# Products without a reader in TensorE's waits: at the fronts' heads, at the head of attention and in the mixture's lists

## The chip, the cores and the metric

One core of one Trainium2 chip runs the whole program. The metric is the device time of one execution in microseconds (us), as the median of several runs. TensorE is called PE in the profile, VectorE DVE, ScalarE ACT, GpSimd POOL and SyncE SP; SPq and ACTq are transfers issued by SP and ACT.

## The reference, cut to what matters

The input x is (2, 2048, 256), so 4096 rows of 256. The reference is three residual blocks in a row:

```python
x = x + 0.5 * ffn(layernorm(x))                 # f1
x = x + attn_and_moe(layernorm(x))              # m
x = x + 0.5 * ffn(layernorm(x))                 # f2
```

```python
# ffn: 16 experts, each picks the 512 rows with the highest sigmoid gate
scores = sigmoid(h @ gate_w.T); topk_score, topk_ids = top_k(scores.T, 512)
eo = silu(h[topk_ids] @ gw.T + gb) * (h[topk_ids] @ up_w.T + up_b)
eo = eo @ down_w.T + down_b                     # times the score, added to the picked rows
shared = (silu(h @ sh_gate.T) * (h @ sh_up.T)) @ sh_down.T
# attn_and_moe: rmsnorm, q k v g projections, rotary, phi = elu + 1, a running state
# S = S + k v, Z = Z + k per chunk of 64 rows, g * (q S) / (q Z), output projection;
# then 8 experts of hidden width 1024, two per row, at most 1280 rows each, in order of row
```

## The kernel before, in words

Everything is float32. A product that needs nearly full precision is made of three (`product`, lines 146 to 151): both operands are split into a high and a low part of type fp32r, and high by high, high by low and low by high are summed. A product of whole float32 operands, as those on line 1670 with `zeros` (also the transposes, which take `ident`), goes to TensorE as it stands.

The program has three blocks and each has a head in which TensorE has little to do.

**A front** (`ffn_front`, tags f1s and f2s) works on 8 groups of 512 rows. SP loads the rows, DVE takes their statistics (line 563), POOL the root (line 336), ACT normalises them (`norm`, line 505, four activations for a group), PE transposes them (`turn(g)`, line 381, 8 transposes), ACT rounds the transposed group to its high part (`high_part`, line 511), DVE subtracts for the low part (line 571), and PE multiplies with the gate's weights (`score(g)`, line 393, 8 products). PE's order is turn(0), turn(1), score(0), turn(2), score(1) and so on; ACT's is norm(0), norm(1), high_part(0), norm(2), high_part(1), norm(3), high_part(2), and from group 4 on also one slice of the shared expert's weights, for which it waits for their transfer (`w_in`). Before turn(0) PE waits for `ident` and for the first normalised group. After that the front runs the shared expert and finds the lists of its 16 experts; then `run_experts` runs them.

**Attention** (`attention`, tag ma) works on 32 tiles of 128 rows in rounds. `rounds` (line 1553 on) gives each engine, in each round n, the steps of several tiles at different lags: for PE turn_a (lag 2, line 1700), project_qk (lag 3, line 1717 and `product`), project_vg (lag 3), chunks (lag 5, line 1727), turn_q (lag 6), numerators (lag 7), turn_o, project_o (lag 8), score (lag 9). Before the rounds PE waits for `set_up`, clears the two state tiles with products of `zeros` (line 1670), and waits for five constants' transfers (`const_in`); its first step then waits for ACT's first normalised tile (`ma_a`, line 1823). The tile `ps_vg` is first written in earnest by project_vg(0).

**The mixture** (`run_experts` with `planes`, tag me) begins with the lists: DVE picks the two experts of each row and marks them in `sel_b` (line 889), PE sums the marks with a triangle and with ones (lines 862 and 863, bf16, 256 columns), DVE works out positions and writes one-hot planes (`moved`, `hot`, lines 762 and 767), PE multiplies those (`products`, line 772, 32 products of 40 columns), DVE writes the ids (line 782), POOL gathers the rows (line 1064), PE transposes them (`turn(0, i)`, line 1133), DVE splits them (lines 1304 and 1308), and PE begins the experts' products (`into`). The rest of the lists is made beside the first experts.

All engines run their instructions in order, and PE has one queue: what is put ahead of a wait is executed before what stands behind it.

Of the kernel before, what the change touches and what calls it, by code (L numbers as in the profile page):

```python
# [15 lines left out]
P = 128  # L16
# [11 lines left out]
BATCH, SEQ, D = 2, 2048, 256  # L28
# [30 lines left out]
class Scope(ExitStack):  # L59

    left = []
# [84 lines left out]
def product(pe, out, left, right, first, last):  # L146

    (lh, ll), (rh, rl) = left, right
    pe.matmul(out, lh, rh, start=first, stop=False, skip_group_check=True)  # L149
    pe.matmul(out, lh, rl, start=False, stop=False, skip_group_check=True)  # L150
    return pe.matmul(out, ll, rh, start=False, stop=last, skip_group_check=True)  # L151

def as_f32(ap):
# [36 lines left out]
def ffn_front(nc, tag, x_in, gate_w, shared_w, expert_w, consts, h_rows, acc_out, ids, first, last):  # L191
# [18 lines left out]
    with Scope(nc, tag) as s:  # L210
        ident, raw = first.ident, first.raw
# [18 lines left out]
        out = s.sb("out", [P, 2, GT, D])  # L230
# [16 lines left out]
        ps_down = s.ps("down", (P, GT, D))  # L247
# [124 lines left out]
        def _(pe):  # L372
            pe.wait_ge(ident_in, 16)

            def turn(g):
                pe.wait_ge(h_done, g + 1)
                if g >= 2:
                    pe.wait_ge(lo_done, g - 1)
                for k in range(K):
                    for t in range(GT):  # L380
                        ins = pe.transpose(turned[g % 2][:, k * GC + t * P:k * GC + (t + 1) * P],
                                           h_ring[g % H_RING][:, t, k * P:(k + 1) * P], ident[:])
                ins.then_inc(turn_done, 1)

            def score(g):

                if g == 0:
                    pe.wait_ge(gz_lo_done, 1)
                pe.wait_ge(lo_done, g + 1)
                at = slice(GZ_AT - E * g, GZ_AT - E * g + P)  # L390
                for k in range(K):
                    for a, b in ((gz_hi, ht_hi), (gz_hi, ht_lo), (gz_lo, ht_hi), (gz_lo, ht_lo)):
                        ins = pe.matmul(ps_wide[:], a[:, k, at], b[:, g, k, :], start=(g == 0 and k == 0 and a is gz_hi
                                                                                      and b is ht_hi),
                                        stop=(g == G - 1 and k == K - 1 and a is gz_lo and b is ht_lo),
                                        skip_group_check=True)
                ins.then_inc(score_done, 1)
# [8 lines left out]
            def into(n):  # L406

                g, f = n // F_T, n % F_T
                if g == 0:
                    pe.wait_ge(w_lo_done, f + 1)  # L410
                if n >= 2:
                    pe.wait_ge(act_f_done, n - 1)
                for j, ps in enumerate((ps_gate, ps_up)):
                    for k in range(K):
                        w0 = (j * K + k) * P
                        last = product(pe, ps[:, n % 2], [w[:, f, w0:w0 + P] for w in (w_hi, w_lo)],
                                       [a[:, g, k, :] for a in (ht_hi, ht_lo)], k == 0, k == K - 1)
                    last.then_inc((gate_done, into_done)[j], 1)
                    if j == 0:
                        count(n, 0)  # L420

            def down(n):
                g, f = n // F_T, n % F_T
                wait_low(pe, n)
                if f == 0 and g:
                    pe.wait_ge(out_done, g)
                for t in range(GT):
                    last = product(pe, ps_down[:, t, :],
                                   [a[:, n % A_RING, t * P:(t + 1) * P] for a in (act_hi, act_lo)],
                                   [w[:, f, 2 * K * P:] for w in (w_hi, w_lo)],  # L430
                                   f == 0 and t % 2 == 0, f == F_T - 1)
                    if t == 0:
                        count(n + LAG, 1)
                last.then_inc(down_done, 1)
# [7 lines left out]
            def offset(i):  # L442

                pe.wait_ge(sums_done, i + 1)
                if i == 0:
                    pe.matmul(ps_count[:, 4:5], same[:], sums[:, 0:1], start=True, stop=False, skip_group_check=True)
                    ins = pe.matmul(ps_count[:, 4:5], before[:], sums[:, 1:2], start=False, stop=True, skip_group_check=True)
                else:
                    ins = pe.matmul(ps_count[:, 5:6], before[:], sums[:, 2:3], start=True, stop=True)
                ins.then_inc(offset_done, 1)  # L450
# [8 lines left out]
            def slots(n, half):  # L459

                if half == 0:
                    pe.wait_ge(moved_done, n + 1)
                    pe.wait_ge(hot_done, n + 1)
                for x in range(T * half, T * half + T):
                    ins = pe.matmul(ps_slots[n][:, half], hot[n][:, :, :, x].rearrange("p f l -> p (f l)"),
                                    moved[n][:, :, :, x], start=(x == 0), stop=(x % T == T - 1),
                                    skip_group_check=True)
                if half:
                    ins.then_inc(slots_done, 1)

            last = {STEPS: lambda: slots(1, 0), STEPS + 1: lambda: slots(1, 1)}
            extra = {LISTS + 1: [lambda: offset(0)], LISTS + 2: [lambda: offset(1)], LISTS + 3: [turn_positions],
                     LISTS + 9: [lambda: slots(0, 0)], LISTS + 10: [lambda: slots(0, 1)]}
            for g in range(G + 1):
                if g < G:
                    turn(g)
                if g:
                    score(g - 1)
# [319 lines left out]
class Lists:  # L798
# [55 lines left out]
        act.wait_ge(self.gate_asked, 1)  # L854
        act.activation(self.ratio[:], self.ratio[:], ACT.Exp).then_inc(self.gate_ready, 1)

    def tensor(self, pe):
        pe.wait_ge(self.ident_in, 16)
        flat = self.sel_b[:].rearrange("p e t -> p (e t)")
        pe.wait_ge(self.tri_done, 2)  # L860
        pe.wait_ge(self.sel_done, 1)
        pe.matmul(self.ps_before.rearrange("p e t -> p (e t)"), self.tri[:], flat, start=True, stop=True)
        pe.matmul(self.ps_total.rearrange("p e t -> p (e t)"), self.ones[:], flat, start=True, stop=True
                  ).then_inc(self.prefix_done, 1)
        pe.wait_ge(self.moved_done, 1)
        pe.wait_ge(self.hot_done, 1)
        self.planes.products(pe, self.ps_slots, 0, T).then_inc(self.slots_done, 1)
        pe.wait_ge(self.placed, 1)

    def vector_planes(self, dve):  # L870
# [61 lines left out]
def run_experts(nc, tag, E, NT, gated, w_dram, bias_dram, down_bias, consts, h_rows, acc,  # L932
# [18 lines left out]
    ident, raw, rows, raw_in, rows_in, acc_stored = first.for_experts()  # L951
# [5 lines left out]
    with Scope(nc, tag) as s:  # L957
# [8 lines left out]
        out = s.sb("out", [P, 2, NT, D])  # L966
# [5 lines left out]
        ps_down = s.ps("down", (P, NT, D))  # L972
# [6 lines left out]
        if planes:  # L979
# [3 lines left out]
            lists = Lists(s, E, NT, planes, *list_parts, w_dram, consts, h_rows, gather_ids, scatter_ids, lists_first,  # L983
                          *by_expert, second_slots)
# [139 lines left out]
        def _(pe):  # L1124
# [12 lines left out]
            def down(e, st):  # L1137
                f, c = at_step(e, st)
                t0, t1 = chunks(e)[c]
                pe.wait_ge(act_done, e * S + (st + 1 + ACT0))  # L1140
                if f == 0:
                    pe.wait_ge(read_out, e * C + min(c, C - 1) + 1)
                    if last_chunk(e, c):
                        pe.wait_ge(read_out, e * C + READ0 + 1)
                for t in range(t0, t1):
                    at = slice((t - t0) * P, (t - t0 + 1) * P)
                    last = product(pe, ps_down[:, sum_at(e, c, t), :], [a[:, st % A_RING, at] for a in (act_hi, act_lo)],
                                   [w[:, f, IN * K * P:] for w in (w_hi, w_lo)],
                                   f == 0 and (t % 2 == 0 or last_chunk(e, c)), f == F_T - 1)
                    if last_chunk(e, c) and f == F_T - 1:  # L1150
                        last.then_inc(tail_summed, 1)
                if not (last_chunk(e, c) and f == F_T - 1):
                    last.then_inc(down_done, 1)
# [36 lines left out]
            pe.sem_inc(landed, 2)  # L1190
            pe.sem_inc(read_out, READ0)
            if planes:
                lists.tensor(pe)
            for i in range(2):
                turn(0, i)
            for st in range(LAG):
# [270 lines left out]
def attention(nc, tag, x_in, acc, w, consts, norm2, cst, rb, logits, h_rows, spare, last):  # L1467
# [14 lines left out]
    with Scope(nc, tag) as s:  # L1482
        ident, mask = s.sb("ident", [P, P]), s.sb("mask", [P, PW])
# [7 lines left out]
        zeros, square = s.sb("zeros", [P, D]), s.sb("square", [P, D])  # L1491
# [24 lines left out]
        ps_qk, ps_vg = s.ps("ps_qk"), s.ps("ps_vg")  # L1516
# [149 lines left out]
        def _(pe):  # L1666
            pe.wait_ge(set_up, 1)
            for u in range(2):

                pe.matmul(ps_state[u][:].rearrange("p k c -> p (k c)"), zeros[:, 0:P], zeros[:, 0:K * PW], start=True, stop=False,  # L1670
                          skip_group_check=True)
            pe.wait_ge(const_in, 16 * N_CONST)

            def turn_x2(r):
# [467 lines left out]
```

## Time and profile before

| | us |
|---|---|
| median of 3 runs | 2326.55 (2320.1 to 2326.57) |
| the profiled execution, whole | 2322.24 |
| its span | 2320.4 |
| PE busy | 2185.2, 94% |
| DVE busy | 1667.7, 72% |
| ACT busy | 896.4, 39% |
| POOL busy | 877.5, 38% |
| mean granted clock of TensorE | 0.963 of full speed |

The busy times are those of the one profiled execution. A granted clock of 1.00 is 2.4 GHz and 0.50 is 1.2 GHz. All times within the program are counted from the start of the span. Front 1 takes the span from 0 on, attention begins near 774, the mixture near 1012, front 2 near 1539.

### The profile page before, as it was taken

To read this page: it belongs to the slowest core of one execution; us is meant where nothing else is said; L and a number is where in the kernel's file an instruction comes from. 1 tells how busy PE (TensorE), PEld (TensorE's weight loads), DVE (VectorE), ACT (ScalarE), POOL (GpSimd) and SP (SyncE) were. 2 spreads that over 40 slices of the span, in tenths; PEclk is the share of its full clock that TensorE was granted. 3 is DMA by queue.
4 is the path that set the end of the run, shared out by engine and by line. 5 is a ranking of instruction groups with operands and counts; after the bars stand their busy time and mean duration, and the time that the engine had idled before them with its cause. 6 is when DMAs were issued, how large, how long until landed. Compare 5 with 4: busy or idle time off the path is not lost. (4 is left out here: it accounts for less than half of the span.)

```text
span 2320.4 us, 38964 instructions
## 1 busy us (share of the span) xinstructions
PE 2185.2 (94%) x14172; PEld 1921.2 (83%) x14172; DVE 1667.7 (72%) x3549; ACT 896.4 (39%) x1667; POOL 877.5 (38%) x895
## 2 busy tenths in 40 slices
PE   7998999999999699938999999979998999999998
PEld 5888888888888578827899999967897888888888
DVE  5775777777777589856776666656766777777776
ACT  5222333333333378822333333444212333333332
POOL 4221233333233489932544444343212332332332
PEclk9997999999999799969999999989998999999999
DMA  5003444554444411132434444361014444454452
GB/s 185 28 28 117 120 125 113 142 128 117 134 129 98 130 52 45 47 86 54 87 80 83 85 84 86 51 164 54 28 55 125 129 127 123 129 133 118 130 136 46
DMA packets 154110, 228.04 MB, mean 98 GB/s; under 512 B 33472, under 2 KB 104512, under 8 KB 153920
## 3 DMA queue, kind: packets, MB, share of 16 engines
q1 hardware_dynamic: 103664, 158.35, 21.8%
q0 software_dynamic: 39936, 55.93, 14.1%
q10 hardware_dynamic: 10320, 11.27, 1.4%
q8 instruction: 114, 1.87, 0.3%
q14 instruction: 76, 0.62, 0.1%
HBM read 171.09 MB, written 54.39 MB: 97 GB/s over the span
## 5 line engine op out<-in xcount | busy, mean ns | idle before, releaser
L1240 ACT ACTIVATE me_act_f<-me_in,me_bias 128x512 f32<-128x512 f32 (+1 forms) x192 | 119.3, 621 | 294.0 <-PE me_in L151 293.8
L1240 ACT ACTIVATE f2e_silu<-f2e_in,f2e_bias 128x512 f32<-128x512 f32 (+1 forms) x136 | 90.3, 664 | 341.1 <-PE f2e_in L151 293.1
L1240 ACT ACTIVATE f1e_silu<-f1e_in,f1e_bias 128x512 f32<-128x512 f32 (+1 forms) x136 | 90.3, 664 | 340.2 <-PE f1e_in L151 292.3
L149 PE MATMUL f2e_in<-f2e_xt_hi,f2e_w_hi 128*128 128x512 f32 (+1 forms) x544 | 208.6, 383 | 3.6 <-DVE f2e_xt_lo L1300 2.0
L149 PE MATMUL f1e_in<-f1e_xt_hi,f1e_w_hi 128*128 128x512 f32 (+1 forms) x544 | 208.5, 383 | 3.6 <-DVE f1e_xt_lo L1300 2.0
L151 PE MATMUL f1e_in<-f1e_xt_hi,f1e_w_lo 128*128 128x512 f32 (+1 forms) x544 | 207.7, 382 | 0.0
L151 PE MATMUL f2e_in<-f2e_xt_hi,f2e_w_lo 128*128 128x512 f32 (+1 forms) x544 | 207.7, 382 | 0.0
L150 PE MATMUL f2e_in<-f2e_xt_lo,f2e_w_hi 128*128 128x512 f32 (+1 forms) x544 | 207.3, 381 | 0.0
L150 PE MATMUL f1e_in<-f1e_xt_lo,f1e_w_hi 128*128 128x512 f32 (+1 forms) x544 | 207.2, 381 | 0.0
L149 PE MATMUL me_down<-me_w_hi,me_act_hi 128*128 128x256 f32 x640 | 184.2, 288 | 0.0
L150 PE MATMUL me_down<-me_w_lo,me_act_hi 128*128 128x256 f32 x640 | 180.2, 282 | 0.0
L151 PE MATMUL me_down<-me_w_hi,me_act_lo 128*128 128x256 f32 x640 | 179.8, 281 | 0.0
L1338 DVE SCALAR_TENSOR_TENSOR f2e_act_f<-f2e_in,f2e_bias,f2e_silu 128x512 f32<-128x512 f32 (+1 forms) x136 | 97.8, 719 | 107.3 <-ACT f2e_silu L1240 81.9
L1338 DVE SCALAR_TENSOR_TENSOR f1e_act_f<-f1e_in,f1e_bias,f1e_silu 128x512 f32<-128x512 f32 (+1 forms) x136 | 97.8, 719 | 107.2 <-ACT f1e_silu L1240 82.0
L1341 DVE CAST me_act_hi<-me_act_f 128x512 fp32r<-128x512 f32 (+1 forms) x192 | 74.1, 386 | 124.4 <-ACT me_act_f L1240 116.1
L1077 POOL DMA_INDIRECT after_moe<-me_out,me_sid x78 | 128.6, 1648 | 84.9 <-DVE me_out L1354 64.0
L1077 POOL DMA_INDIRECT out<-f2e_out,f2e_sid x62 | 98.9, 1595 | 146.1 <-DVE f2e_out L1354 132.1
L1077 POOL DMA_INDIRECT after_ffn<-f1e_out,f1e_sid x62 | 98.9, 1595 | 145.9 <-DVE f1e_out L1354 131.8
L149 PE MATMUL f2e_down<-f2e_w_hi,f2e_act_hi 128*128 128x256 f32 x512 | 147.3, 288 | 0.8 <-DVE f2e_act_lo L1342 0.5
L149 PE MATMUL f1e_down<-f1e_w_hi,f1e_act_hi 128*128 128x256 f32 x512 | 147.3, 288 | 0.8 <-DVE f1e_act_lo L1342 0.5
L149 PE MATMUL me_in<-me_xt_hi,me_w_hi 128*128 128x512 f32 (+1 forms) x384 | 138.6, 361 | 7.6 <-DVE me_act_lo L1342 5.7
L151 PE MATMUL f1e_down<-f1e_w_hi,f1e_act_lo 128*128 128x256 f32 x512 | 144.2, 282 | 0.0
(463 smaller groups left out, 6952.6 us busy)
## 6 DMA issues: line engine op xcount, KB each, us to landing
f_raw<-in_ffn_w SPq DMA_DIRECT2D x256, 384.0 KB, 3.6
m_raw<-in_moe_w SPq DMA_DIRECT2D x64, 256.0 KB, 3.0
f1s_x_all<-in_x SPq DMA_DIRECT2D x8, 512.0 KB, 7.7
after_ffn<-f1s_out SPq DMA_DIRECT2D x8, 512.0 KB, 2.9
after_moe<-ma_x_all SPq DMA_DIRECT2D x32, 128.0 KB, 1.7
m_h<-ma_h SPq DMA_DIRECT2D x32, 128.0 KB, 1.7
f2s_x_all<-after_moe SPq DMA_DIRECT2D x8, 512.0 KB, 5.9
out<-f2s_out SPq DMA_DIRECT2D x8, 512.0 KB, 2.9
```

The lines of the kernel that those rows point to most:

```text
L149: pe.matmul(out, lh, rh, start=first, stop=False, skip_group_check=True)
L150: pe.matmul(out, lh, rl, start=False, stop=False, skip_group_check=True)
L151: return pe.matmul(out, ll, rh, start=False, stop=last, skip_group_check=True)
L1077: pool.indirect_dma_start(out=acc, out_offset=bass.IndirectOffsetOnAxis(ap=sid[:, j:j + 1], axis=0), in_=out_tile(e, b, j), in_offset=None ...
L1240: act.activation(dst[:, st % 2, 0:n], ps_in[st % 2][0][:, 0:n], func, bias=bias[:, b, f:f + 1]).then_inc(silu_done, 1)
L1338: own.step(dve.scalar_tensor_tensor(act_n, ps_in[st % 2][1][:, 0:n], bias[:, b, F_T + f:F_T + f + 1], silu[:, st % 2, 0:n], ALU.add, ALU.m ...
L1341: own.step(dve.tensor_copy(hi_n, act_n))
```

## The change

A helper issues a fixed number of products whose result nobody reads, and four places call it: the fronts' head (which both fronts have), the lists twice, the head of attention once. Each writes to a tile of PSUM that is not yet in use. Nothing else is moved or removed.

```diff
+def keep_busy(pe, out, left, right, count):
+    for _ in range(count):
+        pe.matmul(out, left, right, start=True, stop=True, skip_group_check=True)
 # ffn_front, PE, after the wait for ident and ahead of turn(0); f32, 128 columns
+            keep_busy(pe, ps_down[:, 0, 0:P], ident[:], ident[:], 30)
             for g in range(G + 1):
 # Lists.tensor; tri is bf16 128x128, flat is sel_b, bf16, 256 columns
-    def tensor(self, pe):
+    def tensor(self, pe, idle):
         ...
         pe.matmul(self.ps_total.rearrange("p e t -> p (e t)"), self.ones[:], flat, start=True, stop=True
                   ).then_inc(self.prefix_done, 1)
+        keep_busy(pe, idle, self.tri[:], flat, 64)
         pe.wait_ge(self.moved_done, 1)
         pe.wait_ge(self.hot_done, 1)
         self.planes.products(pe, self.ps_slots, 0, T).then_inc(self.slots_done, 1)
+        keep_busy(pe, idle, self.tri[:], flat, 40)
         pe.wait_ge(self.placed, 1)
 # run_experts, PE
-                lists.tensor(pe)
+                lists.tensor(pe, ps_down[:, 0, :])
 # attention, PE, after the two products of line 1670 (x2); zeros is f32, 256 columns
+            keep_busy(pe, ps_vg[:, 0:D], zeros[:, 0:P], zeros[:], 48)
             pe.wait_ge(const_in, 16 * N_CONST)
```

## Rows read from the trace of the kernel before

**Rows 1.** The page's first line.
```profile
span 2320.4 us, 38964 instructions
```
**Rows 2.** Waits of PE: total us, times, longest.
```profile
PE ma_ps_aq L1700 <- ACT ma_a L1823: 13.6, 1, 13.6
```
**Rows 3.** Stretches: length, busy per engine (instructions), granted PE clock, DMA share, GB/s.
```profile
48.20:51.60 3.40, 1.42 (x8) 0.87 (x7) 2.80 (x12) 1.36 (x3) 0.00 (x0) 1.00 0.20 21
51.60:55.00 3.40, 3.40 (x16) 2.91 (x15) 1.81 (x7) 0.00 (x0) 0.00 (x0) 0.50 0.46 56
775.20:799.00 23.80, 7.41 (x20) 5.58 (x21) 8.29 (x19) 7.10 (x12) 10.71 (x15) 0.50 0.92 278
...
1106.40:1109.60 3.20, 2.02 (x26) 2.02 (x27) 3.13 (x11) 0.35 (x1) 0.00 (x0) 1.00 0.00 0
1109.80:1113.00 3.20, 3.20 (x20) 3.20 (x19) 1.21 (x3) 0.00 (x0) 0.00 (x0) 0.50 0.28 56
```
**Rows 4.** Line 1670 (ns min/median/max), then order of time, PE: start, us, what, count.
```profile
L1670 PE MATMUL ma_state<-ma_zeros x4: 434/434/596, 775.8 to 776.7; 128*128 128x136 f32 x4
...
776.20 0.89 PE L1670 MATMUL ma_state<-ma_zeros 128*128 128x136 f32 x3
...
1021.60 0.42 PE L863 MATMUL me_in<-me_sel_b,me_ones 128*128 128x256 bf16 x1
```
**Rows 5.** Order of time, PE, head of attention [idle before, releaser].
```profile
790.68 0.66 PE L1700 MATMUL ma_ps_aq<-ma_ident,ma_a 128*128 128x128 f32 x2 [13.59 <-ACT ma_a L1823]
793.53 0.77 PE L1717 MATMUL ma_ps_qk<-ma_bias_rows,ma_pick 128*128 128x512 f32 x1 [2.19 <-DVE ma_bias_rows L2022]
...
799.40 0.40 PE L1717 MATMUL ma_ps_qk<-ma_bias_rows,ma_pick 128*128 128x512 f32 x1
...
802.39 0.40 PE L151 MATMUL ma_ps_vg<-ma_w_hi,ma_at_lo 128*128 128x512 f32 x1
804.05 0.45 PE L1727 MATMUL ma_state<-ma_v,ma_phi 64*64 64x68 f32 x8 [1.27 <-DVE ma_phi L1966]
...
822.14 0.39 PE L149 MATMUL ma_ps_o<-ma_wo_hi,ma_ot_hi 128*128 128x256 f32 x1 [1.95 <-DVE ma_ot_lo L2007]
```
**Rows 6.** Order of time, head of front 1, with the landing of `ident` (last number).
```profile
1.22 0.49 SPq L305 DMA_DIRECT2D f_ident<-in_consts  x1
...
11.20 1.94 PE L381 MATMUL f1s_gate<-f_ident,f1s_h 128*128 128x128 f32 x8 [11.20 <-ACT f1s_h L505]
...
12.15 2.07 ACT L505 ACTIVATE f1s_h<-f1s_x_all,f1s_shift,f1s_rstd 128x256 f32<-128x256 f32 x4 [1.09 <-POOL f1s_shift L337]
...
21.54 1.02 ACT L511 CAST f1s_ht_hi<-f1s_gate 128x1024 fp32r<-128x1024 f32 x1 [1.57 <-PE f1s_gate L381]
...
23.20 1.03 PE L381 MATMUL f1s_up<-f_ident,f1s_out 128*128 128x128 f32 x8
...
f_ident<-in_consts SPq DMA_DIRECT2D x1, 64.0 KB, 3.8
```
**Rows 7.** The same in front 2.
```profile
1538.99 0.33 SPq L305 DMA_DIRECT2D f_ident<-in_consts  x1
...
1551.00 1.94 PE L381 MATMUL f2s_gate<-f_ident,f2s_h 128*128 128x128 f32 x8 [12.99 <-ACT f2s_h L505]
...
1566.10 0.84 ACT L527 CAST f2s_w_hi<-f_raw 128x768 fp32r<-128x768 f32 x1 [1.05 <-DMA f_raw<-in_shared_w]
...
f_ident<-in_consts SPq DMA_DIRECT2D x1, 64.0 KB, 1.8
```
**Rows 8.** Order of time, PE, from the lists to the first expert.
```profile
1032.12 2.72 PE L772 MATMUL me_turn<-m_moved,m_hot 128*128 128x40 f16 x32 [10.10 <-DVE m_hot L767]
...
1040.65 1.09 PE L1133 MATMUL me_turn<-m_ident,m_rows 128*128 128x128 f32 x4 [5.81 <-issue]
...
1043.70 1.09 PE L1133 MATMUL me_turn<-m_ident,m_rows 128*128 128x128 f32 x4 [1.97 <-DVE me_xt_lo L1308]
...
1046.67 0.79 PE L149 MATMUL me_in<-me_xt_hi,me_w_hi 128*128 128x512 f32 x1 [1.88 <-DVE me_xt_lo L1308]
```

## The prediction

> **What bounds the kernel now.** I read the page first: the span is 2320.4 us [rows 1], and TensorE (PE) is busy for 94% of it. So time can be gained where PE waits, or where it works at the lower clock. The list of PE's waits came next: the longest is 13.6 us, once, for ACT's first tile of attention [rows 2]. The fronts' first transposes come after 11.20 us [rows 6] and 12.99 us [rows 7] of idleness, the lists' one-hot products after 10.10 us [rows 8]. Third I read stretches with their granted clock. In 48.20:51.60 PE is busy for 1.42 us of 3.40 at clock 1.00, and in the next stretch, though busy without a pause, it has 0.50 [rows 3]. Attention starts cold: 0.50 from 775.2 to 799.0 [rows 3]. Last I read the order of time at each of the four places, to see which instruction each wait releases and what stands behind it in PE's queue, for that is what a product put ahead of the wait can delay.
>
> A wait that ends when another engine is ready isn't shortened by what PE does meanwhile. The most that the added products can bring is a warm clock (2.4 GHz, not 1.2) for the work that follows, as long as they are through before it is ready. So every place has two numbers: when the products end, and what warm work behind them is worth.
>
> **Prices.** For float32 operands the nearest row is line 1670, products of 136 columns: a record is 434 ns long and three of them take 0.89 us, so one begins every (890 - 434) / 2 = 228 ns; the line has four records for its two products [rows 4], so a product is two records, 456 ns for 136 columns, cold. By columns, 128 cost 429 ns and 256 cost 858 ns cold. Warm I take half, 215 and 429 ns, since 8 transposes take 1.94 us cold and 1.03 us warm [rows 6]. The upper bound is the ratio of the three-part products: a round of 13 products and 2 transposes takes 5.87 us cold (793.53 to 799.40) and 2.99 + 0.23 = 3.22 us warm (799.40 to the start of the last at 802.39, plus one) [rows 5]; that is 0.55, or 472 ns for 256 columns. The bf16 products of the lists have one record each [rows 4]. A three-part product of 512 columns is 5.87 / 13.6 = 0.43 us cold and 0.237 us warm, so 256 columns cost 0.215 and 0.12 us.
>
> How long the first products stay cold: at 51.6 the clock was low and at 55.0 it was back, with PE busy throughout [rows 3]; in attention PE worked from 793.53 and the clock was still 0.50 at 799.0 [rows 3, 5]. So 3.4 to 5.6 us of steady work at the lower clock; I take 5. A cold stretch of 5 us does the work of 2.5 warm ones, so it adds 2.5 us to a batch's warm length.
>
> **Attention, 48 products.** They can start when line 1670 is through: 776.20 + 3 x 0.228 = 776.9. Warm length 48 x 0.429 = 20.6 us, plus 2.5: they end at 800.0 (bounds: 3.4 us cold, 799.2; 472 ns each, 776.9 + 22.7 + 2.8 = 802.4). But the first tile is ready at 790.68 [rows 5]. The transposes stand behind the products in PE's queue, so attention starts 9.3 us later. All its steps hang on that first turn_a: no engine has other work there.
>
> What the warm start gives back. (a) From the transposes to the first project_qk is 2.85 us before (793.53 - 790.68); of that DVE was kept for about 0.7 us by statistics of later rows, which will be done by then, and the transposes are cold; I take 2.0, a gain of 0.85. (b) The round from 793.53 to 799.40 falls from 5.87 to 3.22 us of PE, but its successor waits for the low part of the tile transposed in the middle of it, through ACT and DVE, so I take 3.5: gain 2.4. (c) The next start, 804.05, waits for phi [rows 5], through ACT, POOL and DVE, whose instructions don't get faster; it follows at the same distance or a little less: 0.2. Together 3.5 us (bounds 0, if other engines set each start; 4.8, if the round shrinks by all of 5.87 - 3.22 and PE's 1.27 us wait for phi goes as well). The later starts, as 822.14, wait for DVE [rows 5], so they just move along. After the pads PE pauses for 2 us again, as in the stretch after which the clock fell, and I count 0.3 for a chance of that. Attention: +9.3 - 3.5 + 0.3 = +6.1 us (bounds +2.5 and +12).
>
> The Trainium skill, "TensorE: Matmul & The Clock Gate", section "Back-to-back issue gap", gives the gap between products as columns divided by the clock, whatever the type. The trace disagrees for float32: 456 ns cold for 136 columns, where the rule says 113. By that rule the 48 products would be through long before 790.68, and attention would gain instead of lose; it is the second rival below.
>
> **Front 1, 30 products of 128 columns.** `ident` lands at 1.22 + 3.8 = 5.0 us [rows 6]. 30 x 0.215 + 2.5 = 9.0: they end at 14.0, later than 11.20. The 8 transposes then take 1.03 us, to 15.0. What waits for them is ACT's high_part(0), which can't start ahead of the end of norm(1) at 12.15 + 2.07 = 14.2 [rows 6]: 0.8 us lost. Behind that ACT goes without a pause up to high_part(2), which before waited 1.57 us for the cold PE [rows 6]; with warm score(0) and turn(2) that wait goes, and ACT is late by its own chain only. Net -1.57 + 0.8 = -0.8 us (bounds: pads through by 13.2, -1.6; 0.24 us each, 0).
>
> **Front 2.** `ident` lands at 1540.8 [rows 7], the products end at 1549.8, ahead of 1551.00: no delay. ACT gains the same 1.4 us at high_part(2), but at 1566.10 it waits 1.05 us for the shared weights' transfer [rows 7], which nothing here moves: the gain is given back. 0 (bounds -0.4 and +0.5).
>
> **The lists, 64 and 40 products.** The 64 begin at about 1022.0 (1021.60 + 0.42) and take 64 x 0.12 + 2.5 = 10.2 us, to 1032.2, when `hot` is ready at 1032.12 [rows 8]: no delay to speak of (bounds 0 and 0.6). The 32 products of 40 columns take 2.72 us cold [rows 8]; later ones of the kind run at clock 1.00 in 1106.40:1109.60, and behind them it is 0.50 [rows 3]. So the small products don't hold the clock, and the 40 behind them begin at 1034.7 near a fall: 4.8 us warm, 7.3 with 5 us cold, ending between 1039.5 and 1042.0; the rows arrive at 1040.65. I take 0.2 us late. Two groups of transposes at the higher clock gain 0.5 each, but the second waits for DVE and for rows anyway: -0.5 together. Between 1040.65 and 1046.67 PE works for 2.2 us of 6.0 [rows 8], which is less than in 48.20:51.60, so the experts' first products are cold as before. Sum -0.3 us (bounds -3 and +2).
>
> The Trainium skill, same page, section "Why this matters for your kernels", asks for no long pause between bursts to stay at the higher clock. The pauses here are of about 2 us, and so was the one ahead of the fall at 51.6 [rows 3]; the trace is the stricter. By the rule the first 12 products of the mixture would be warm, 12 x (0.43 - 0.237) = 2.3 us less; that is the low bound above.
>
> **The sum.** +6.1 - 0.8 + 0 - 0.3 = +5.0 us. Against the profiled execution's 2322.24 that is 2327.2. The median of the runs is 4.3 us above it (their lowest is 2.1 below it), so the median of the changed kernel comes to 2331.5 by the runs and less if the next median of before lies nearer the profiled one: I say 2331.
>
> **The rivals.** (A) Products of zeros don't count as work for the clock. Then all 48 run cold: 776.9 + 48 x 0.858 = 818.1, which is 27.4 us after 790.68; only the 0.85 of (a) comes back, with the rest as above: +25.5, 2352. It decides from the point where the clock is still 0.50 at 783. For it: line 1670 shows zeros only at 0.50. Against it: these are two products after a pause, and their 228 ns for 136 columns is the pace per column of the transposes of real rows. (B) A float32 product costs by its columns alone, or TensorE's clock holds through the pauses. Then the 48 take 48 x 0.12 + 2.5 = 8.3 us and are through at 785; attention starts at 790.68 but the clock may fall again before; if it holds, attention gains 3.5, the fronts 1.6, the lists 2.6: -8, 2318.5. Against it stands the row of line 1670. (C) The ramp of attention gives nothing back, because ACT, POOL and DVE set each start, and the clock falls again: +9.3 + 1.5 for attention, +10 in all, 2336.5.
>
> **How the numbers follow.** Forecast 0.68, A 0.08, B 0.08, C 0.16. This kernel's measurement can tell 0.3%, 7 us, from no change. The forecast's own range is +1 to +8 us, of which about a seventh is over 7; with A and nearly all of C the slower side has 0.10 + 0.08 + 0.14 = 0.32; faster is B's larger half, 0.06; the rest, 0.62, is no measurable change. The range takes the forecast and C, and the lowest of the runs shown as a start: 2323 to 2341; A and B are outside.
>
> **What would show it.** In the profile after: the row of the 48 products begins near 777 and ends near 800, and the wait for `ma_a` is gone, with the first turn_a right behind them. Records of 256 columns should be two for a product and 215 ns apart at clock 1.00. The clock should be 1.00 from about 782. project_qk(0) should come 2.0 us behind turn_a, the next round 3.5 us later. Front 1's wait of 1.57 us should be gone and front 2's 1.05 us wait for the transfer be over 2. In the mixture the first products at 0.50 would show the lists' part right. It would be wrong if the 48 end ahead of 791, or at 818, or if attention's last product isn't 4 to 9 us later, counted from the end of f1's experts.

## The result, and the profile after

The changed kernel has a median of 2327.3 us over 21 runs (2323.63 to 2336.3), the kernel before 2321.9 us over 21 runs beside it (2319.25 to 2326.7). The ratio is 1.0022, with a 95% interval of 1.0016 to 1.0029: 5.4 us slower by the medians, which is within the 0.3% that the prediction called no measurable change.

The profiled execution of the changed kernel took 2336.3 us. It is the slowest of the 21 and 9.0 us above their median, so its total can't be set against [rows 1]; its stretches can. The table counts each stretch from the stage's own first product to the next stage's, which takes out what unchanged code did in front of it.

| stretch | before | after | difference |
|---|---|---|---|
| span's start to front 1's first shared product | 41.39 | 41.30 | -0.1 |
| attention's first product (clearing) to its first turn_a | 14.86 | 24.28 | +9.4 |
| the same to its first chunks | 28.24 | 34.32 | +6.1 |
| the same to the lists' first product | 245.62 | 252.64 | +7.0 |
| the lists' first product to the mixture's first | 25.24 | 24.28 | -1.0 |
| the mixture's last down product to front 2's first shared product | 44.4 | 48.9 | +4.5 |
| the whole span | 2320.4 | 2334.5 | +14.1 |

Attention's and the lists' first product in the kernel before, from which its distances are counted (attention's in the changed kernel stands in the second fence below, the lists' in the third):

```profile
775.82 1.28 PE L1670 MATMUL ma_state<-ma_zeros 128*128 128x136 f32 x4 [2.28 <-DVE ma_v L1905]
...
1021.43 0.37 PE L862 MATMUL me_in<-me_sel_b,me_tri 128*128 128x256 bf16 x1 [12.10 <-DVE me_sel_b L889]
```

**Attention.** First the stretches of the changed kernel, with their columns as in [rows 3].

```profile
774.00:775.40 1.40, 0.00 (x0) 0.00 (x0) 0.81 (x4) 0.00 (x0) 1.06 (x1) 0.99 0.00 0
775.40:782.20 6.80, 6.09 (x16) 5.10 (x17) 1.71 (x5) 0.00 (x0) 2.16 (x3) 0.50 0.53 92
782.20:800.20 18.00, 18.00 (x85) 15.81 (x85) 4.75 (x10) 3.90 (x5) 6.21 (x9) 1.00 1.06 351
800.20:804.20 4.00, 2.31 (x12) 1.67 (x11) 1.11 (x2) 1.36 (x3) 0.73 (x1) 1.00 0.23 76
```

The last number but two is the granted clock. It is 1.00 from 782.2 on, on products of zeros alone. Now the order of time of PE in the changed kernel (start, length, what, count, idle before and releaser), which answers to [rows 5]:

```profile
776.11 1.27 PE L1679 MATMUL ma_state<-ma_zeros 128*128 128x136 f32 x4 [2.28 <-DVE ma_v L1915]
777.18 23.38 PE L157 MATMUL ma_ps_vg<-ma_zeros 128*128 128x256 f32 x96
800.39 0.38 PE L1710 MATMUL ma_ps_aq<-ma_ident,ma_a 128*128 128x128 f32 x2
802.46 0.47 PE L1727 MATMUL ma_ps_qk<-ma_bias_rows,ma_pick 128*128 128x512 f32 x1 [1.69 <-DVE ma_bias_rows L2032]
...
806.13 0.50 PE L1727 MATMUL ma_ps_qk<-ma_bias_rows,ma_pick 128*128 128x512 f32 x1 [0.19 <-DVE ma_at_lo L1939]
...
810.43 0.45 PE L1737 MATMUL ma_state<-ma_v,ma_phi 64*64 64x68 f32 x8 [0.81 <-DVE ma_phi L1976]
```

The 48 products are 96 records and take 23.38 us. The wait of [rows 2] is gone: no releaser stands at the first turn_a, which means that it was ready and queued. What was a wait for ACT is now a wait for PE's own queue, and the first turn_a comes 9.4 us later than before.

**The lists**, the same view, against [rows 8]:

```profile
1028.75 0.37 PE L869 MATMUL me_in<-me_sel_b,me_tri 128*128 128x256 bf16 x1 [12.08 <-DVE me_sel_b L898]
...
1029.13 8.25 PE L157 MATMUL me_down<-me_sel_b,me_tri 128*128 128x256 bf16 x64
1039.44 2.73 PE L779 MATMUL me_turn<-m_moved,m_hot 128*128 128x40 f16 x32 [2.06 <-DVE m_hot L774]
1041.99 6.01 PE L157 MATMUL me_down<-me_sel_b,me_tri 128*128 128x256 bf16 x40
1047.92 0.63 PE L1142 MATMUL me_turn<-m_ident,m_rows 128*128 128x128 f32 x4
1050.52 0.63 PE L1142 MATMUL me_turn<-m_ident,m_rows 128*128 128x128 f32 x4 [1.97 <-DMA m_rows<-m_h,me_gid]
1053.04 0.79 PE L149 MATMUL me_in<-me_xt_hi,me_w_hi 128*128 128x512 f32 x1 [1.88 <-DVE me_xt_lo L1317]
1053.63 0.63 PE L150 MATMUL me_in<-me_xt_lo,me_w_hi 128*128 128x512 f32 x1
```

The 64 are through 2.06 us before `hot` is ready. The 40 end just as the gathered rows arrive: the transposes begin 19.17 us after the lists' first product, 19.22 before. They take 0.63 us instead of 1.09. The first expert's products are cold (0.79, then 0.63 us) as they were.

**The fronts**, PE and ACT in order of time, against [rows 6] and [rows 7]:

```profile
5.15 9.64 PE L157 MATMUL f1s_down<-f_ident 128*128 128x128 f32 x60 [5.15 <-DMA f_ident<-in_consts]
...
14.63 1.04 PE L387 MATMUL f1s_gate<-f_ident,f1s_h 128*128 128x128 f32 x8
...
15.70 1.01 ACT L518 CAST f1s_ht_hi<-f1s_gate 128x1024 fp32r<-128x1024 f32 x1 [1.26 <-PE f1s_gate L387]
...
21.46 1.00 ACT L518 CAST f1s_ht_hi<-f1s_gate 128x1024 fp32r<-128x1024 f32 x1
...
1548.81 8.59 PE L157 MATMUL f2s_down<-f_ident 128*128 128x128 f32 x60 [2.84 <-DMA f_ident<-in_consts]
...
1558.77 1.09 PE L387 MATMUL f2s_gate<-f_ident,f2s_h 128*128 128x128 f32 x8 [1.36 <-ACT f2s_h L512]
```

In front 1 ACT's third high part has no wait any more (1.57 us before), but its first one got a new wait of 1.26 us, and its norm(1) began 0.22 us later, after a wait for POOL (12.37 where [rows 6] have 12.15). The net is 0.08 us (21.54 to 21.46).

### The profile page after: what moved, and what is told of

It reads as the page before. It is cut to its first block and busy times, and to the rows that moved or that the text cites. A ratio compares the mean times of both kernels' runs of the same rounds, so it can differ in the third digit from the quotient of the medians.

```text
span 2334.5 us, 39602 instructions
## 1 busy us (share of the span) xinstructions
PE 2237.0 (96%) x14492; PEld 1968.2 (84%) x14492; DVE 1668.6 (71%) x3549; ACT 895.8 (38%) x1667; POOL 877.0 (38%) x895
## 5 line engine op out<-in xcount | busy, mean ns | idle before, releaser
L150 PE MATMUL f1e_down<-f1e_w_lo,f1e_act_hi 128*128 128x256 f32 x512 | 144.1, 282 | 0.0
```

## The experiments

All ratios are against the kernel before, run on the same chip beside the experiment, with a 95% interval. Each experiment has one profiled execution, and distances in it are taken as in the table above. The helper `keep_busy` is that of the change throughout. The first four runs split the change into its parts.

**Attention's 48 alone.**

```diff
 # the kernel before, with this line only
+            keep_busy(pe, ps_vg[:, 0:D], zeros[:, 0:P], zeros[:], 48)
```

> Only the 48 products at the head of attention are added. Theory 1 (the products overrun the wait and the transposes stand behind them in TensorE's queue): first turn_a 9 to 10 us later than before, the start of chunks(0) 6 to 7 us later, the whole +6 us (ratio 1.0026). Theory 2 (the loss of the changed kernel lies in front 2's head, where the profile shows the shared weights landing late, and in the experts' clock): the whole +2 us or less.

Measured: 2327.67 us (9 runs) against 2321.54 (33 runs), ratio 1.0026 (1.0016 to 1.0036), +6.1 us by the medians. In its profile the 96 records took 21.85 us, 1.5 less than after the change; the first turn_a came 7.9 us late, the first chunks and the lists 4.5 us late. This part alone is enough for the whole slowdown.

**The fronts' 30 alone.**

```diff
+            keep_busy(pe, ps_down[:, 0, 0:P], ident[:], ident[:], 30)
```

> Only the 30 products at each front's head are added. Theory 1: front 1 ends its scores within 0.5 us of before, because the products end near 14.7 and ACT's high_part(0) is late by as much as high_part(2) no longer waits; front 2 unchanged, because ACT waits for the shared weights; the whole 0 us, +-1. Theory 2 (the products hurt front 2): front 2's first shared product 3 to 5 us late against the end of the mixture, the whole +3 to +5 us.

Measured: 2322.15 us (11 runs), ratio 1.0002 (0.9993 to 1.0011). Front 1's first shared product comes at 41.45 (41.39 before), and from the mixture's last product to front 2's first shared one are 44.0 us (44.4 before). Nothing is gained or lost that can be measured. Unchanged attention is 3.9 us longer in this profile: the clock fell at 990.6, in its last rounds, and was 0.50 to 1000, where the kernel before has 1.00. So much a single profile's total can move by itself.

**The lists' 64 and 40 alone.**

```diff
+        keep_busy(pe, idle, self.tri[:], flat, 64)
         ...
         self.planes.products(pe, self.ps_slots, 0, T).then_inc(self.slots_done, 1)
+        keep_busy(pe, idle, self.tri[:], flat, 40)
```

> Only the 64 and the 40 products of the lists are added. Theory 1: into(0) 0.9 us earlier than before counted from the lists' first product, because both groups of transposes are warm, and the first 12 products of the mixture at 427 ns as before; the whole -1 us, within noise. Theory 2 (other phases of the clock among the experts eat it): +0.5 to +2 us.

Measured: 2318.97 us (11 runs), ratio 0.9986 (0.9978 to 0.9995), -2.6 us by the medians. The distance from the lists' first product to the mixture's first falls from 25.24 to 24.40 us. So the part is faster, by more than these 0.84 us; where the rest is from is taken up below. The three parts' medians sum to +6.1 + 0.6 - 2.6 = +4.1 us, and the whole change measured +5.4: within their intervals they add.

**Attention with 26 products.** The products should now be through before the first tile.

```diff
+            keep_busy(pe, ps_vg[:, 0:D], zeros[:, 0:P], zeros[:], 26)
```

> Only attention's products, 26 in place of 48. By the record's pace (0.853 us cold, 0.432 warm, 5 us cold) they end at 776.9 + 11.2 + 2.5 = 790.6, when the first tile is ready. Theory 1: turn_a(0) not late, chunks(0) 2.5 to 3.5 us earlier than before, the whole -3 us (ratio 0.9987). Theory 2 (the ramp got shorter in the changed kernel only because everything else was ready by then): chunks(0) within 1 us of before, the whole 0 us.

Measured: 2320.04 us (12 runs), ratio 0.9998 (0.9989 to 1.0008). The order of time of PE in this run:

```profile
774.65 11.39 PE L157 MATMUL ma_ps_vg<-ma_zeros 128*128 128x256 f32 x52
789.01 0.41 PE L1707 MATMUL ma_ps_aq<-ma_ident,ma_a 128*128 128x128 f32 x2 [2.97 <-ACT ma_a L1830]
791.76 0.77 PE L1724 MATMUL ma_ps_qk<-ma_bias_rows,ma_pick 128*128 128x512 f32 x1 [2.34 <-DVE ma_bias_rows L2029]
```
```profile
789.90:791.70 1.80, 0.00 (x0) 0.00 (x0) 1.61 (x5) 0.91 (x2) 0.92 (x2) 0.50 1.10 348
```

The delay is gone: turn_a comes 14.9 us after attention's start, as before. So is the warm clock: behind the first pause of 2.97 us it was still 1.00, in the second, of 2.34 us, it stood at 0.50 from 789.9 on (0.77 us for the projection's first product, as in [rows 5]), and it came back near 796.6. The first chunks come 27.92 us after the start, 28.24 before. Removing the surplus removes the loss, but what the products would bring is lost in the pauses behind them. The number is that of theory 2, but its reason isn't tested here, as the ramp wasn't warm. The products also ended near 786, not at the 790.6 expected: they ran at the higher clock from the first, which made the first pause longer.

The Trainium skill, "TensorE: Matmul & The Clock Gate", section "Why this matters for your kernels", asks for no long pause between bursts and would let each of these two pass; the clock fell at 789.9 all the same. But only two transposes, 0.41 us, lie between them: if those aren't counted as a burst, it is one pause of 5.7 us, and the trace doesn't contradict the section. Ahead of the fall in [rows 3] PE's longest pause was 1.98 us (48.9 to 50.8), and there it does.

The next four runs ask for attention's delay and clock apart from each other, and whether the places can be fitted.

**Attention with 30, and 4 more in the second pause.**

```diff
+            keep_busy(pe, ps_vg[:, 0:D], zeros[:, 0:P], zeros[:], 30)
 # project_qk(0), ahead of its waits
+                    keep_busy(pe, ps_vg[:, 0:D], zeros[:, 0:P], zeros[:], 4)
```

> Only attention: 30 products ahead of the wait in place of 48, and 4 more in the pause between the first transposes and project_qk(0). With 26 alone the clock fell in that pause of 2.3 us. Theory 1 (the ramp gets shorter when TensorE is warm through it): turn_a(0) 0 to 1.6 us late, chunks(0) 2 to 3.5 us earlier than before counted from line 1670, the whole -2 to -3 us. Theory 2 (phi's chain through ACT, GpSimd and VectorE sets chunks(0) whatever the clock): chunks(0) within 1 us of before.

Measured: 2319.74 us (12 runs) against 2322.95 (35 runs), ratio 0.9986 (0.9976 to 0.9995), -3.2 us. The same view, and one stretch with its clock:

```profile
775.93 13.11 PE L157 MATMUL ma_ps_vg<-ma_zeros 128*128 128x256 f32 x60
790.31 0.41 PE L1707 MATMUL ma_ps_aq<-ma_ident,ma_a 128*128 128x128 f32 x2 [1.26 <-ACT ma_a L1831]
790.55 1.89 PE L157 MATMUL ma_ps_vg<-ma_zeros 128*128 128x256 f32 x8
793.12 0.47 PE L1725 MATMUL ma_ps_qk<-ma_bias_rows,ma_pick 128*128 128x512 f32 x1 [0.67 <-DVE ma_bias_rows L2030]
...
796.78 0.50 PE L1725 MATMUL ma_ps_qk<-ma_bias_rows,ma_pick 128*128 128x512 f32 x1 [0.20 <-DVE ma_at_lo L1937]
...
801.08 0.45 PE L1735 MATMUL ma_state<-ma_v,ma_phi 64*64 64x68 f32 x8 [0.80 <-DVE ma_phi L1974]
```
```profile
775.00:795.00 20.00, 17.70 (x84) 14.98 (x84) 7.10 (x17) 5.25 (x8) 8.36 (x12) 1.00 0.90 268
```

The projections are 3.66 us apart, 5.87 before, and the chunks come 2.5 us earlier from attention's start. The gain arrives at the lists in full (2.9 us) and in the runs (3.2 us). The 30 products ran at the higher clock from the first in this profile (60 records in 13.11 us); two of the runs below show them with a cold start.

**Attention with products of 8 columns**, a delay of the same length at the lower clock.

```diff
+            keep_busy(pe, ps_vg[:, 0:8], zeros[:, 0:P], zeros[:, 0:8], 55)
```

> Only attention: 55 products of 8 columns of float32 in place of the 48 of 256 columns. The row of line 1689 has 213 ns for a record of 8 columns cold, so they take 55 x 2 x 0.213 = 23.4 us, as long as the 48 did, but stream few columns. Theory 1 (the start of attention is late by the queue, and the 3.5 us that came back are the warm clock's): the clock stays at 0.50, turn_a(0) 9.5 us late, chunks(0) 8.5 us late, the whole +8 us. Theory 2 (they came back because the other engines were ready by then): chunks(0) 6 us late as with the 48.

Measured: 2330.1 us (10 runs), ratio 1.0035 (1.0026 to 1.0044), +7.2 us. Order of time, then a stretch:

```profile
775.40 23.47 PE L157 MATMUL ma_ps_vg<-ma_zeros 128*128 128x8 f32 x110
798.73 0.67 PE L1707 MATMUL ma_ps_aq<-ma_ident,ma_a 128*128 128x128 f32 x2
801.08 0.77 PE L1724 MATMUL ma_ps_qk<-ma_bias_rows,ma_pick 128*128 128x512 f32 x1 [1.69 <-DVE ma_bias_rows L2029]
```
```profile
775.00:795.00 20.00, 20.00 (x96) 20.00 (x95) 5.25 (x11) 3.89 (x5) 6.19 (x11) 0.50 0.92 282
```

PE has no idle moment in this stretch, and its clock is 0.50 throughout. The first turn_a is 9.5 us late, as with the change (9.4), and the first chunks 8.1 us late, where the change has 6.1. The 2.0 us between these come from starting the ramp warm; another 1.4 us of the 9.5 come back even with a cold start. From turn_a to the projection are 2.35 us here, 2.07 with the change, 2.85 before: 0.5 of the 0.8 us gained there is DVE having finished its other statistics, and 0.3 the clock. The rest of the 1.4 are the clock's too, since this ramp isn't cold to its end: the clock rose near 804.6, 3.5 us behind the first projection, and in the kernel before at 799.1, 5.6 us behind it. DVE's wait for the value products, which stood ahead of phi, shows it; the first line is the kernel before, the second this run:

```profile
799.61 0.42 DVE L1954 TENSOR_TENSOR ma_g<-ma_ps_vg,ma_bias 128x256 f32<-128x256 f32 x1 [1.00 <-PE ma_ps_vg L151]
...
806.19 0.42 DVE L1961 TENSOR_TENSOR ma_g<-ma_ps_vg,ma_bias 128x256 f32<-128x256 f32 x1
```

**The lists, with 14 products behind each of the two groups of transposes**, so that the first expert begins warm.

```diff
 # beside the 64 and 40
             for i in range(2):
                 turn(0, i)
+                if planes:
+                    keep_busy(pe, ps_down[:, 0, :], lists.tri[:], ..., 14)
```

> Only the lists: the 64 and the 40, and 14 more of the same kind behind each of the first two groups of transposes, where TensorE paused for 1.9 us. Theory 1 (the clock falls in these two pauses): the first 12 products of the mixture take 231 in place of 427 ns, the third step's products start 2 us earlier than with the 64 and 40 alone, the whole -1.5 to -3 us against before, if no group of 14 runs cold and overruns. Theory 2 (something else sets the first experts' steps): no more than the 64 and 40 alone.

Measured: 2322.26 us (11 runs), ratio 1.0002 (0.9994 to 1.0011). In order of time:

```profile
1042.29 1.69 PE L157 MATMUL me_down<-me_sel_b,me_tri 128*128 128x256 bf16 x14
...
1044.89 1.69 PE L157 MATMUL me_down<-me_sel_b,me_tri 128*128 128x256 bf16 x14
1046.93 0.50 PE L149 MATMUL me_in<-me_xt_hi,me_w_hi 128*128 128x512 f32 x1 [0.35 <-DVE me_xt_lo L1318]
...
1052.04 0.47 PE L149 MATMUL me_in<-me_xt_hi,me_w_hi 128*128 128x512 f32 x1 [2.07 <-DVE me_act_lo L1352]
```

The first expert is warm now (0.50 us, then 0.39), so the price of the cold start that the prediction left standing is real and can be had. But the next step waits 2.07 us for DVE's act_lo, where it waited 0.93 us in the run with 64 and 40 alone: 1.1 us of what PE saves are waited away at once. From the lists' first product that step comes after 29.86 us, against 30.78 with 64 and 40, and the runs show no gain at all. The 64 and 40 without the 14 had 0.9986; why that is lost is open.

**All places fitted**: 20 at the fronts, 64, 40, 14 and 14 in the lists, 30 and 4 in attention.

```diff
-            keep_busy(pe, ps_down[:, 0, 0:P], ident[:], ident[:], 30)
+            keep_busy(pe, ps_down[:, 0, 0:P], ident[:], ident[:], 20)
-            keep_busy(pe, ps_vg[:, 0:D], zeros[:, 0:P], zeros[:], 48)
+            keep_busy(pe, ps_vg[:, 0:D], zeros[:, 0:P], zeros[:], 30)
 # and the 4 and the 14 as in the runs above
```

> Everything together with counts fitted to the waits: 20 products at the fronts' heads, 64, 40 and twice 14 in the lists, 30 and 4 in attention. By theory 1 the parts add: front 1 -1, attention -2.5, lists -2.5, -5 to -6 us in all (ratio 0.9976). By theory 2 (what is won is given back at the next wait of another engine) -1 us or less.

Measured: 2319.94 us (11 runs), ratio 0.9986 (0.9974 to 0.9998), -3.0 us: as much as attention's fitted part alone (-3.2), and the parts as they are here gave no more one by one: -0.7 us for the lists with their groups of 14 and +0.6 for the fronts (with 30). They add up within their intervals; what is missing is the 2.6 us of the 64 and 40 without the 14. The forecast by theory 1 (-5 to -6 us) had counted a gain for the 14 that they don't have. Attention's 30 started cold here: 60 records in 15.47 us, turn_a 1.5 us late, the first chunks still 1.7 us earlier than before.

**Lists (64 and 40) with attention's 30 and 4**, nothing at the fronts.

```diff
+        keep_busy(pe, idle, self.tri[:], flat, 64)
+        keep_busy(pe, idle, self.tri[:], flat, 40)
+            keep_busy(pe, ps_vg[:, 0:D], zeros[:, 0:P], zeros[:], 30)
+                    keep_busy(pe, ps_vg[:, 0:D], zeros[:, 0:P], zeros[:], 4)
```

> The two parts that each came out at 0.9986 alone, together and with nothing at the fronts: the lists' 64 and 40 products, and at the head of attention 30 plus 4 ahead of project_qk(0). Theory (the parts are separate places whose gains add): attention's first chunks come 25.7 us after its start (28.24 before), the mixture's first product 24.4 us after the lists' prefix (25.24 before), together -3.4 us or more, ratio about 0.998, since each part alone came to 3.2 us by medians. Rival (the run to run spread from where the clock happens to fall in unchanged code is larger than what the parts give, as when all the fitted parts together came to 0.9986): ratio 0.9986 to 1.000 again, with the same distances in the trace.

Measured: 2318.28 us (12 runs) against 2322.9 (23 runs), ratio 0.9981 (0.9970 to 0.9992), -4.6 us. The first chunks come 26.61 us after attention's start and the mixture's first product 24.35 us after the lists' first, so both places have a gain (-1.6 and -0.9), though attention's is 0.9 us short of the 25.7 expected. The reason is in the order of time:

```profile
776.85 15.66 PE L157 MATMUL ma_ps_vg<-ma_zeros 128*128 128x256 f32 x60
792.34 0.38 PE L1709 MATMUL ma_ps_aq<-ma_ident,ma_a 128*128 128x128 f32 x2
```

The 30 started cold and took 2.6 us more than in the run above, so turn_a came 16.56 us after attention's start, 1.7 us late. An overrun of this size costs part of the gain and not all of it. 0.9981 is what the first theory has, and its interval also holds the rival's 0.9986.

**The lists' 40 alone.**

```diff
         self.planes.products(pe, self.ps_slots, 0, T).then_inc(self.slots_done, 1)
+        keep_busy(pe, idle, self.tri[:], flat, 40)
```

> Only the lists' second group, 40 products behind the one-hot products; the 64 ahead of them are left out. The one-hot products of 40 columns took 2.72 us cold before and 2.71 us behind the 64, so on their own account the 64 change nothing. Theory (only the transposes at the higher clock pay, and the 40 alone warm TensorE): the 40 begin cold at 1033.9 and take about 7 us, 5 of them at 0.50, and end by 1041.5, some 0.5 us after the rows; transposes 0.63 us warm; the mixture's first product 24.5 to 25.2 us after the prefix (24.4 with both, 25.24 with none); ratio 0.9990 to 1.000. Rival (the 64 carry the warm clock to the 40, and without them the 40 end late and cost what they save): the first product 25.3 to 26 us after the prefix, ratio 1.000 to 1.001.

Measured: 2318.71 us (12 runs), ratio 0.9980 (0.9969 to 0.9991), -4.2 us.

```profile
1036.75 2.72 PE L778 MATMUL me_turn<-m_moved,m_hot 128*128 128x40 f16 x32 [10.09 <-DVE m_hot L773]
1039.28 5.96 PE L157 MATMUL me_down<-me_sel_b,me_tri 128*128 128x256 bf16 x40
1045.31 0.63 PE L1140 MATMUL me_turn<-m_ident,m_rows 128*128 128x128 f32 x4
```

The 40 take 5.96 us without the 64 and 6.01 with them, and the mixture's first product comes 24.35 us after the lists' first. The 64 do nothing that these distances show: the 32 products of 40 columns cost 2.7 us at either clock, and behind them the 40 warm TensorE by themselves. Both theories were wrong on how long the 40 take, and the ratio is below what either had, though its interval reaches the first one's 0.9990.

**Where the lists' parts gain more than their 0.9 us.** The profiles were laid over each other by the groups of transposes in the mixture. Up to 78 us behind the lists' first product the run with the 40 alone is 1.3 us ahead of the kernel before, and from 147 us on it is 4.6 us ahead, all of it between. That stretch is unchanged code, with one-hot products of later lists in it. Stretches of the kernel before, behind its first list:

```profile
1130.20:1133.60 3.40, 2.62 (x33) 2.63 (x34) 2.98 (x9) 0.26 (x1) 2.79 (x3) 1.00 0.44 102
1133.60:1137.00 3.40, 3.40 (x17) 3.21 (x16) 0.00 (x0) 0.00 (x0) 2.79 (x3) 0.50 0.72 120
```

and the same place in the run with the 40 alone:

```profile
1133.60:1137.00 3.40, 2.88 (x35) 2.88 (x36) 2.73 (x7) 0.27 (x1) 2.79 (x3) 1.00 0.66 118
1137.00:1140.40 3.40, 3.40 (x26) 3.14 (x25) 0.00 (x0) 0.64 (x2) 2.79 (x3) 1.00 0.70 116
```

The first row of each is the one-hot products, the second the products behind them: the clock fell in one kernel and not in the other. Such a fall lets 17 products through where 26 go at the full clock, some 1.7 us. But a third profile has it the other way, that with 64 and 40 in the lists:

```profile
1128.40:1131.80 3.40, 2.88 (x35) 2.88 (x36) 2.72 (x7) 0.27 (x1) 2.79 (x3) 1.00 0.70 124
1132.30:1135.70 3.40, 3.40 (x14) 2.92 (x13) 0.00 (x0) 0.00 (x0) 2.57 (x3) 0.50 0.77 103
```

PE was just as busy ahead of it (2.88 us of 3.40), and the clock fell. Of the six profiles in which the lists have nothing added, the kernel before among them, five show 10.2 us at the lower clock in this part and one 6.8. The six with the lists' products show 6.8, 3.4 and 6.8 us in the three experiments that came out lowest (64 and 40; 40 alone; 64 and 40 with attention's 30 and 4), and 10.2 us in the other three, the changed kernel among them. So the surplus comes with falls that fail to happen 80 to 150 us behind the added products. Two things speak against reading the runs' gain from this. The 6.8 us are also there in one of the six with nothing added (attention with 8 columns), and the profiled executions of the 64 and 40 and of the 40 alone are the slowest of their 11 and 12. The clocks recorded for all runs say little more: by their means (0.9662 with the 40 alone, 0.9647 before) PE was at the lower clock for 7 us less of the span, with a standard error of 3 us, and the 26 us behind the lists' first product alone account for 6.8 of these in the profiles. By this estimate next to nothing is left for fewer falls elsewhere, where 3.3 us of surplus would need 6.6. So whether the products bring about fewer falls behind them, whether it is chance, and whether falls are what the surplus consists of stays open.

## Why the prediction came out as it did

The sum of +5.0 us stands against +5.4 measured. Attention's term carries it and was right in its parts; that the whole is so near is also luck, since the two smaller terms missed by 0.7 us each in the profile, in opposite directions, and neither miss can be told by the runs of the whole change. The total was further off, with a forecast of 2331 against a median of 2327.3. The 3.7 us between them are mostly the base: the forecast started from a median of 2326.55 over 3 runs, and over 21 it is 2321.9, where the profiled execution had been all along. That the median would come lower by the runs was said, but only 0.5 us were taken off for it.

**Attention, the products' length.** Right: they were to run from 776.9 to 800.0 and ran from 777.18 to 800.4. Two records a product at 215 ns each, warm from 782.2: 20.6 us + 2.8 for the cold stretch, as read out of the row of line 1670 [rows 4]. How long they are cold isn't fixed, though: 96 records took 21.85 us in the run with the 48 alone, and 52 took 11.39, 219 ns each and so warm from the first, in that with 26. By the entry clock the delay is 8 to 9.4 us.

The Trainium skill, "TensorE: Matmul & The Clock Gate", section "Back-to-back issue gap", would have these 48 products through in about 5 us, by an estimate from its formula for 256 columns at the higher clock; the row has 23.38, and without the cold start 20.6, four times as much. The prediction took the formula as one for every type; for whole float32 operands these rows have four times its time, as line 1670 [rows 4] did at the lower clock.

**Attention, what comes back.** (a) 0.85 predicted, 0.78 measured (2.85 to 2.07 us); (b) 2.4 predicted, 2.2 measured (3.67 us for the round, where 3.5 was said); (c) 0.2 predicted, 0.35 measured (the chunks 7.97 us behind the first projection, 10.52 before, less the 2.2). The chunks are 6.1 us late in the profile, and 4.5 in that of the part alone, which shows +6.1 us by its runs. The run with 8 columns confirms the split into a delay and a clock: of the 3.3 us that come back 0.5 are DVE's statistics, done by then, and 2.8 the clock's. The 0.3 us taken for a fall of the clock behind the products found none there: it was 1.00 up to 828 and fell once near 831; in the kernel before it fell twice between 804 and 828 (0.74 in 804:808, 0.70 in 824:828).

**Rivals.** A (zeros don't count) falls by the stretch 782.20:800.20 at 1.00. B (price by columns, or the clock holds) falls by the 23.38 us, and its other half by the run with 26, where the clock fell in the pauses. C (nothing comes back) falls by the distance of the projections.

**Front 1** was mis-sized: -0.8 predicted, -0.1 found. The products took 9.64 us and not 9.0 and the first transposes came at 14.63 and not 14.0, so ACT's first high part lost 1.26 us (0.8 predicted) against the 1.57 us won, and norm(1) was 0.2 us late besides. The upper bound of 0 was the true value: so narrow a net of two terms of 1 us each can't be had from a stretch of unknown cold time. **Front 2** was right for the products (no delay: 1.36 us of wait for ACT remain), but the gain at high_part(2) was not the 1.4 us taken: its wait for PE went from 1.37 to 0.79 us only, as the products ended at 1557.4 in time and the clock still fell at 1560.4, among sparse transposes. Of the 4.5 us by which this head is longer in the profile after, 3.3 are its wait for the shared weights,

```profile
1576.79 0.83 ACT L534 CAST f2s_w_hi<-f_raw 128x768 fp32r<-128x768 f32 x1 [4.31 <-DMA f_raw<-in_shared_w]
```

the predicted growth of the 1.05 us wait, but by more than the gain handed on to it. The added products aren't needed for that: in the other runs the distance is 44.0 to 48.0 us, 44.0 with the fronts' products alone and 48.0 in one with nothing added there. With 1.6 us more among the mixture's experts and 1.6 in front 2's lists (runs with nothing added there have up to 1.5) it is 7.7 us of this profile's 14.1, near the 9 us by which this execution lies above its median.

**The lists** were mis-sized: -0.3 predicted, -1.0 in the profile, -2.6 (64 and 40) and -4.2 us (40 alone) by the runs. The failed term is that of the two groups of transposes, -0.5 together: each gives its 0.46 us in full, since what waits for them, DVE's two subtractions of about 1.9 us, comes behind each and moves up with it. And no delay came from the 40 (0.2 was taken). Right were the 64 (no delay) and the cold first products of the mixture. What was not in the sum at all is the rest of what the runs gave, 1.8 and 3.3 us, whose cause is open. How much of it the whole change had can't be told: +5.4 us against +6.1 for attention alone lie within each other's intervals.

## What to carry to other kernels

Products without a reader in a wait should be through before the releaser. What they overrun is lost up to the little that the engines behind catch up meanwhile (0.5 us here), against a warm start that was worth 2.5 us: 1.5 and 1.7 us of overrun left 1.7 and 1.6 us, 9.4 us cost 6.1. Size them by the records' pace of their own type at both clocks (a float32 product is two records, 437 ns at the higher clock for 256 columns, a bf16 one 109 ns), for the worst entry clock, and leave the rest of the wait open. A short pause behind them (two of 2.3 and 3.0 us here) takes the clock back, so bridge the last pause ahead of the real work: 30 + 4 products gave 0.14%, 26 gave nothing, 48 cost 0.26%. A few per mille are judged by rounds of runs, since one profile of this kernel moves by 4 us through a clock fall in code nobody changed.

## What the hardware showed that was not expected

Attention's head begins after 2.28 or 2.29 us of idleness at PE in every profile, and was cold in some and warm in others: the same code with the same pause. The added products took 218 to 261 ns a record on the average (60 records in 13.11 and in 15.66 us).
